# Projecting the second half of the tokens ahead of the expert lists, and moving the first attention loads from ScalarE's queue to SyncE's

## The chip, the cores and the metric

The kernel runs on one core of a Trainium2 chip. The metric is the device time of one execution in microseconds, as the median of several runs. PE is the matrix engine (TensorE), DVE the vector engine, ACT the scalar engine, POOL the general one (GpSimd); SP (SyncE) only issues DMAs. ACT, SP and POOL each issue DMAs into a queue of their own, and all queues are served by 16 DMA engines.

## What is computed

The reference is a model of two layers over 4 sequences of 1024 tokens of width 128. Each layer normalises its input, puts it through an attention and through a mixture of experts, and adds the attention's output times the silu of the experts' output. All times of this text lie between the first layer's attention and the second's:

```python
xn = _layernorm(x, axis=-1)                       # layer 1, x from layer 0
s = _L1_attn_ref(xn, Wq, Wk, Wv, Wo, ...)         # causal, 16 half-heads of 8, difference of two softmaxes
g = _silu(_L1_ffn_ref(xn, router_w, w1, b1, w2, b2))
x = x + s * g

# in _L1_ffn_ref: 8 experts, the two best of each token
topk_logits, topk_idx = jax.lax.top_k(x @ router_w.T, 2)
probs = softmax(topk_logits)
y[e] = gelu(x @ w1[e].T + b1[e]) @ w2[e].T + b2[e]        # 128 -> 256 -> 128
out = sum over the two experts of probs * y[e]
```

## The kernel before

The program has four stages in a row: `token_stage` (layer 0's projections and experts), the attention of layer 0, `routed_stage` (layer 1's projections and experts), and the attention of layer 1. A stage is a block: every engine runs its own list of instructions, in the order in which it is written, and waits on semaphores. An engine enters the next stage when all have finished this one. The change lies in `routed_stage` alone.

**Tiling.** The 4096 tokens are 8 groups of 512 (`GROUPS`), each of 4 tiles of 128; groups 0 to 3 are chunk 0, groups 4 to 7 chunk 1 (`CG` is 4). Tokens are *routed* by chunk: `route(c)` on DVE finds the two best experts of every token and the slot of each in a list sorted by expert, with each expert padded to whole steps of 128 slots. A list has `STEPS` = 39 steps in `QUADS` = 10 quads of four (the last of three). POOL *scatters* the normalised rows of the chunk into the list in DRAM (`xs_dram`) with 32 indirect DMAs of one tile each (L1155). Two scatters, two lists: quads 0 to 9 are the first, 10 to 19 the second.

**A quad of a list.** SP loads its slots into `XS`, a ring of 5 quads (`load_slots`, L1182; from quad 5 on it waits until quad q - 5 has been turned). PE turns it (`turn_slots`, L1338, always one quad ahead), DVE copies the turned slots to `XST` (`slots`, L1491). For each step DVE copies the expert's first matrix to `W` (L1484), PE makes the hidden layer (L1347), ACT its Gelu (L1273), PE the result (L1356) and DVE adds the bias into `Y` (`add_bias`, L1498), three steps behind its own copies of `W`. ACT stores quad q - 2 to `y_dram` during step 2 of quad q (`store_y`, L1238). `Y` is a ring of three quads: the first `add_bias` of quad q, which DVE makes as the last thing ahead of the slots of quad q + 1, waits until the store of quad q - 3 has landed.

**A group's projection.** PE makes q and k (`project_qk`, L1314) and v (`project_v`, L1320) of a group. DVE takes q and k out of PSUM with a clamp (`take`, L1469), and ACT and DVE split them into three bfloat16 parts: ACT rounds the first part (`first_part`, L1221), DVE makes the rest (`second_rest`, L1474), ACT rounds the second part (`second_part`, L1225), DVE makes the third (`third_part`, L1478). ACT copies v (`values`, L1231). SP stores v with one DMA (`store_v`, L1162) and the parts with seven (`store_qk`, L1170 and L1173). `PARTS` and `VA` are rings of two groups, so `first_part(f)` waits until group f - 2 has been stored.

**The order before.** All engines route chunk 0; then groups 0 to 3 are projected beside the first scatter; then chunk 1 is normalised, turned and routed; then the lists start at once, while POOL scatters chunk 1. Groups 4 to 7 are projected inside the first list, one to every second quad (`projected = {1: 4, 3: 5, 5: 6, 7: 7}`), with two banks of PSUM of their own. The 2.6 MB of expert weights are loaded by SP behind the store of group 1 (L1194).

**First loads of attention.** The attention of layer 1 needs keys and values of sequence 0, which are groups 0 and 1. `first_loads_of_attention` loads the values (`VV`, 544 KB, `load_piece` with k = 2) and the two pieces of the keys. A piece is three DMAs of 24, 16 and 8 rows, and a row is 16 KB in one partition:

```python
for s0, parts in KRUNS:                      # (0, 3), (3, 2), (5, 1)
    row = k % 2 * HALF + s0 * DH
    eng.dma_start(to[row:row + parts * DH, b % 2, :, :].rearrange("r p t -> r (p t)"),
                  src[b][0:parts, k % 2].rearrange("s d p t -> s d (p t)"))
```

Before the change ACT issues them after quad 1 of the first list. In the attention stage the same function loads the keys of the next sequence, one piece at a time.

Of the kernel before, what the change touches and what calls it, by code (L numbers as in the profile page):

```python
# [14 lines left out]
P = 128  # L15
# [43 lines left out]
XR = 5  # L59
# [364 lines left out]
def build(nc, ins, out):  # L424
    ctx = ExitStack()
    with ctx:
# [630 lines left out]
        def routed_stage(stage):  # L1057
# [61 lines left out]
            v_v = v_dram[1].rearrange("(g t p) d -> g p t d", t=GT, p=P)  # L1119
            last_quad = STEPS - 4 * (QUADS - 1)  # L1120

            def proj_bank(f, k):
                return bank[:, 2 + k if f < CG else (1, 7, 1)[k], :]

            def quad_size(q):
                return last_quad if q % QUADS == QUADS - 1 else 4
# [8 lines left out]
            def experts_of(engine, c, q):  # L1135
# [3 lines left out]
                                                                     min_val=0, max_val=E - 1,  # L1139
                                                                     skip_runtime_bounds_check_because="a count that is cut at E - 1")  # L1140
                return values

            projected = {1: 4, 3: 5, 5: 6, 7: 7}

            with nc.Block() as block:
                @block.gpsimd
# [11 lines left out]
                @block.sync  # L1158
                def _(sp):
                    def store_v(f):  # L1160
                        sp.wait_ge(v_ready, f + 1)
                        sp.dma_start(v_v[f], VA[:, f % 2, :, :, :].rearrange("p t h d -> p t (h d)")).then_inc(v_stored[f % 2], 16)  # L1162

                    def store_qk(f):
                        b, c = divmod(f, 2)
                        span = slice(c * GROUP, (c + 1) * GROUP)
                        sp.wait_ge(parts_ready, f + 1)
                        for part, s0, ns in QRUNS:
                            for hh in range(2):
                                sp.dma_start(q_dram[b][hh, s0:s0 + ns, :, :, span].rearrange("s d p t -> (d p) s t"),  # L1170
                                             PARTS[hh * HALF:(hh + 1) * HALF, c, part, 0, None, :].broadcast_to([HALF, ns, GROUP]))\
                                  .then_inc(qk_stored[c], 16)
                        sp.dma_start(k_dram[b][:, :, :, :, span].rearrange("s h d p t -> (h d p) s t"), PARTS[:, c, :, 1, :])\  # L1173
                          .then_inc(qk_stored[c], 16)

                    def load_slots(q):
                        c, i = divmod(q, QUADS)
                        sp.wait_ge(scattered[c], 16 * 2 * CT)
                        if q >= XR:
                            sp.wait_ge(xs_psum, q - XR + 1)  # L1180
                        size = quad_size(q)
                        sp.dma_start(XS[:, q % XR, 0:size, :], xs_dram[c].rearrange("(s p) d -> p s d", p=P)[:, 4 * i:4 * i + size, :])\  # L1182
                          .then_inc(xs_in[q % XR], 16)

                    for to, src in loads:
                        sp.dma_start(to, src).then_inc(route_in, 16)
                    load_chunk(sp, 1)
                    sp.wait_ge(v_ones, 1)
                    for f in range(CG):
                        store_v(f)  # L1190
                        store_qk(f)
                        if f == 1:
                            for to, src in expert_loads:
                                sp.dma_start(to, src).then_inc(expert_in, 16)  # L1194
                    for u in range(QR):
                        load_q(1, sp, u)
                    for q in range(CHUNKS * QUADS):
                        load_slots(q)
                        if q - 6 in projected:
                            store_v(projected[q - 6])  # L1200
                            store_qk(projected[q - 6])
                    for c in range(2):
                        sp.wait_ge(v_stored[c], 16 * GROUPS // 2)
                    for c in range(2):
                        sp.wait_ge(qk_stored[c], QKS * (GROUPS // 2))

                @block.scalar
                def _(act):
# [18 lines left out]
                    def values(f):  # L1227
                        act.wait_ge(v_psum, f + 1)
                        if f >= 2:
                            act.wait_ge(v_stored[f % 2], 16 * (f // 2))  # L1230
                        act.activation(VA[:, f % 2, :, :, 0:VD], proj_bank(f, 2).rearrange("p (t h d) -> p t h d", t=GT, d=VD),  # L1231
                                       ACT.Copy).then_inc(v_ready, 1)

                    def store_y(q):
# [2 lines left out]
                        act.wait_ge(y_ready, steps_before(q) + size)  # L1237
                        act.dma_start(y_dram[c].rearrange("(s p) d -> p s d", p=P)[:, 4 * i:4 * i + size, :], Y[:, q % 3, 0:size, :])\  # L1238
                          .then_inc(y_out[q % 3], 16)

                    def first_loads_of_attention():
                        for c in range(2):
                            act.wait_ge(qk_stored[c], QKS)
                            act.wait_ge(v_stored[c], 16)
                        load_piece(1, act, 0, 2)
                        for k in range(2):
                            load_piece(1, act, 0, k)

                    for f in range(CG):
                        turned(f)  # L1250
# [8 lines left out]
                    for f in range(CG, GROUPS):  # L1259
                        turned(f)  # L1260
                    lean_of(1)
                    act.wait_ge(expert_in, 16 * len(expert_loads))
                    for c in range(CHUNKS):
                        act.wait_ge(steps_ready, c + 1)
                        for i in range(QUADS):
                            q = c * QUADS + i
                            for k, e in enumerate(experts_of(mybir.EngineType.Activation, c, i)):
# [7 lines left out]
                                last.then_inc(hid_ready, 1)  # L1275
                                if k == 2 and q >= 2:
                                    store_y(q - 2)
                            if q in projected:
                                first_part(projected[q])
                            if q - 1 in projected:  # L1280
                                values(projected[q - 1])
                                second_part(projected[q - 1])
                            if q == 1:
                                first_loads_of_attention()
                    for q in range(CHUNKS * QUADS - 2, CHUNKS * QUADS):
                        store_y(q)

# [1 line left out]
                def _(pe):  # L1289
# [16 lines left out]
                    def project_qk(f):  # L1306
                        if f:
                            pe.wait_ge(v_ready, f)
                        if f == CG:
                            pe.wait_ge(steps_ready, CHUNKS)  # L1310
                        for k, name in enumerate("qk"):
                            if f:
                                pe.wait_ge(qk_taken, 2 * f - 1 + k)
                            pe.matmul(proj_bank(f, k), w[name, 1], XT[:, f, :], start=True, stop=True).then_inc(qk_psum, 1)  # L1314

                    def project_v(f):
                        if f >= CG:
                            pe.wait_ge(qk_taken, 2 * f + 1)
                        for t in range(GT):
                            last = pe.matmul(proj_bank(f, 2)[:, t * P:(t + 1) * P], XT[:, f, t * P:(t + 1) * P], w["v", 1],  # L1320
                                             start=True, stop=True)
                        last.then_inc(v_psum, 1)

# [50 lines left out]
                    for f in range(CG, GROUPS):  # L1374
                        if f + 1 < GROUPS:
                            turn(f + 1)
                        logits(f)
                    places(1)
                    pe.wait_ge(expert_in, 16 * len(expert_loads))
                    behind = []  # L1380
                    turn_slots(0)
                    for c in range(CHUNKS):
                        pe.wait_ge(steps_ready, c + 1)
                        for i in range(QUADS):
# [3 lines left out]
                            for k, e in enumerate(experts_of(mybir.EngineType.PE, c, i)):  # L1388
# [2 lines left out]
                                if len(behind) == 2:  # L1391
                                    result(*behind.pop(0))
                                behind.append((q, k, s, e))
                            if q in projected:
                                project_qk(projected[q])
                            if q - 1 in projected:
                                project_v(projected[q - 1])
                    for step in behind:
                        result(*step)

# [1 line left out]
                def _(dve):  # L1402
# [61 lines left out]
                    def take(f):  # L1464
                        if f >= 2:
                            dve.wait_ge(p1_ready, f - 1)
                        for k in range(2):
                            dve.wait_ge(qk_psum, 2 * f + k + 1)
                            dve.tensor_scalar(FQ[:, f % 2, k, :], proj_bank(f, k), CLAMP, -CLAMP, ALU.min, ALU.max)\  # L1469
                               .then_inc(qk_taken, 1)  # L1470

                    def second_rest(f):
# [40 lines left out]
                    chunk_normalise(dve, 1)  # L1513
                    dve.drain()
                    route(1)
                    dve.wait_ge(expert_in, 16 * len(expert_loads))
                    behind = []
                    for c in range(CHUNKS):
                        for i in range(QUADS):
                            q = c * QUADS + i  # L1520
                            slots(q)
                            for k, e in enumerate(experts_of(mybir.EngineType.DVE, c, i)):
                                s = step_index(c, 4 * i + k)
                                weights(s, e)
                                if len(behind) == 3:
                                    add_bias(*behind.pop(0))
                                behind.append((q, k, s, e))
                                if q - 1 in projected and k == 0:
                                    take(projected[q - 1])
                                if q - 1 in projected and k == 2:  # L1530
                                    second_rest(projected[q - 1])
                                if q - 2 in projected and k == 2:
                                    third_part(projected[q - 2])
                    for step in behind:
                        add_bias(*step)

# [584 lines left out]
```

## Time and profile before

| what | value |
|---|---|
| median of 3 runs | 1943.1 us (1938.15 to 1947.88) |
| the profiled execution | 1949.2 us, span 1947.3 us |
| routed stage | from 1139.7 to 1366 us of the span |
| first scatter, groups 0 to 3 projected | 1161 to 1197.7 us |
| first list, with groups 4 to 7, beside the second scatter | 1228.5 to 1315.3 us |
| second list | 1315.3 to 1365.7 us |

The span runs from the first to the last instruction; the execution's own time is 1.9 us more. Positions are microseconds from the start of the span. Busy times of engines overlap. "q" behind an engine's name means its sequencer, which issues DMAs; the numbers of such a row are the start of the first issue and the time until the end of the last, and not the transfer. q10 is the DMA queue of ACT, q1 that of SP, q0 that of POOL. PEclk is the clock granted to PE as a share of full speed.

### The profile page before, as it was taken

To read this page: it belongs to the slowest core of one execution; us is meant where nothing else is said; L and a number is where in the kernel's file an instruction comes from. 1 tells how busy PE (TensorE), PEld (TensorE's weight loads), DVE (VectorE), ACT (ScalarE), POOL (GpSimd) and SP (SyncE) were. 2 spreads that over 40 slices of the span, in tenths; PEclk is the share of its full clock that TensorE was granted. 3 is DMA by queue.
4 is the path that set the end of the run, shared out by engine and by line. 5 is a ranking of instruction groups with operands and counts; after the bars stand their busy time and mean duration, and the time that the engine had idled before them with its cause. 6 is when DMAs were issued, how large, how long until landed. Compare 5 with 4: busy or idle time off the path is not lost. (4 is left out here: it accounts for less than half of the span.)

```text
span 1947.3 us, 77969 instructions
## 1 busy us (share of the span) xinstructions
PE 1597.2 (82%) x33422; PEld 1245.4 (64%) x33422; DVE 1295.9 (67%) x1809; ACT 1176.5 (60%) x1532; POOL 1196.5 (61%) x1536
## 2 busy tenths in 40 slices
PE   6888799999999999999999663668678788788786
PEld 4666677778777778877777542568355455455554
DVE  5552768777787777777777534455767776777782
ACT  2332478778777877877777532245366566566565
POOL 4755568987888888898798635500434455445543
PEclk9898799999999999999999875789689898898898
DMA  3355022322232223232212217453121121121100
GB/s 98 100 167 158 24 76 80 98 80 58 95 102 82 70 79 102 72 89 72 78 52 64 81 40 239 130 150 109 53 50 35 43 55 32 41 63 28 30 24 13
DMA packets 190356, 151.53 MB, mean 78 GB/s; under 512 B 93508, under 2 KB 179535, under 8 KB 184511
## 3 DMA queue, kind: packets, MB, share of 16 engines
q1 hardware_dynamic: 162870, 103.80, 18.7%
q10 hardware_dynamic: 20088, 27.00, 4.5%
q0 software_dynamic: 7056, 15.74, 2.7%
q8 instruction: 267, 4.37, 0.9%
q14 instruction: 75, 0.61, 0.1%
HBM read 98.91 MB, written 46.79 MB: 75 GB/s over the span
## 5 line engine op out<-in xcount | busy, mean ns | idle before, releaser
L1847 ACT ACTIVATE a_EX<-bank 128x1024 f32<-128x1024 f32 x624 | 615.8, 1025 | 258.1 <-PE bank L1656 221.4
L1977 DVE TENSOR_TENSOR a_PM<-bank,a_PM 128x1024 f32<-128x1024 f32 x336 | 401.2, 1221 | 130.3 <-PE bank L1656 118.7
L1776 POOL TENSOR_TENSOR a_SN<-a_SN,a_MB 128x1024 f32<-128x1024 f32 x176 | 420.9, 2428 | 46.7 <-DMA a_MB<-m_dram 42.1
L2000 DVE TENSOR_REDUCE a_M<-bank 128x2 f32<-128x1024 f32 (+3 forms) x304 | 339.6, 1164 | 96.6 <-PE bank L1669 62.6
L1940 PE MATMUL bank<-a_EX,VV 128*32 128x128 f32 x9984 | 364.1, 290 | 2.0 <-ACT a_EX L1847 1.4
L1656 PE MATMUL bank<-QS,KS 51*128 51x128 bf16 (+1 forms) x4992 | 237.3, 230 | 92.5 <-DMA QS<-a_MP 25.0
L1940 PEld LDWEIGHTS bank<-a_EX,VV 128*32 128x32 f32 x9984 | 273.4, 116 | 48.3 <-issue 19.1
L1656 PEld LDWEIGHTS bank<-QS,KS 51*128 51x128 bf16 (+1 forms) x4992 | 158.7, 100 | 183.9 <-issue 54.4
L1843 ACT ACTIVATE a_SN<-bank 128x1024 f32<-128x1024 f32 x176 | 176.8, 1025 | 60.1 <-PE bank L1635 57.9
L1635 PE MATMUL bank<-QP,rel_t 112*128 112x32 bf16 x5632 | 197.8, 177 | 3.3 <-issue 3.2
L1851 ACT ACTIVATE a_SN<-a_SN 128x1024 f32<-128x1024 f32 x176 | 184.1, 1058 | 22.0 <-POOL a_SN L1776 21.7
L1635 PEld LDWEIGHTS bank<-QP,rel_t 112*128 112x128 bf16 x5632 | 170.2, 96 | 4.3 <-issue 4.1
L1656 PE MATMUL bank<-QS,KR 48*128 48x128 bf16 (+1 forms) x2688 | 125.5, 226 | 31.7 <-DVE a_PM L1977 14.6
L1630 PE MATMUL bank<-QN,KS 112*128 112x64 bf16 x2816 | 141.3, 193 | 7.2 <-PEq L700 5.7
L1669 PE MATMUL bank<-KS,QS 48*128 48x128 bf16 (+3 forms) x1152 | 118.2, 294 | 29.3 <-DVE a_M L2000 16.4
L1745 POOL DMA_INDIRECT a_XG<-y_dram,KR x64 | 63.1, 985 | 127.4 <-DMA y_dram<-t_Y 91.3
L565 POOL COPY QP<-QS 48x1024 bf16<-48x1024 bf16 x64 | 140.9, 2202 | 0.0
L1656 PEld LDWEIGHTS bank<-QS,KR 48*128 48x128 bf16 (+1 forms) x2688 | 80.5, 98 | 77.0 <-DVE a_PM L1977 32.7
L1984 DVE TENSOR_TENSOR a_PM<-a_SN 128x1024 f32<-128x1024 f32 x64 | 94.3, 1473 | 33.0 <-ACT a_SN L1843 26.7
L1630 PEld LDWEIGHTS bank<-QN,KS 112*128 112x128 bf16 x2816 | 106.5, 98 | 12.6 <-issue 10.4
L1940 PE MATMUL bank<-a_SN,VV 128*32 128x128 f32 x2816 | 106.0, 290 | 4.3 <-ACT a_SN L1851 3.9
L1155 POOL DMA_INDIRECT xs_dram<-KR x64 | 64.8, 1013 | 71.3 <-DVE KR L1456 39.7
(205 smaller groups left out, 2346.7 us busy)
## 6 DMA issues: line engine op xcount, KB each, us to landing
a_MB<-m_dram SPq DMA_DIRECT2D x32, 1024.0 KB, 5.3
QS<-q_dram SPq DMA_DIRECT2D x192, 96.0 KB, 3.0
q_dram<-t_PARTS SPq DMA_DIRECT2D x32, 192.0 KB, 3.1
k_dram<-t_PARTS SPq DMA_DIRECT2D x16, 384.0 KB, 3.6
KS<-k_dram ACTq DMA_DIRECT2D x16, 384.0 KB
QS<-a_MP SPq DMA_DIRECT2D x384, 2.0 KB
xs_dram<-bv SPq DMA_DIRECT2D x26, 192.0 KB, 4.5
t_XS<-xs_dram SPq DMA_DIRECT2D x18, 256.0 KB, 3.7
```

Of the source, the lines that this page charges most:

```text
L565: last = pool.tensor_copy(QP[rows, r, :, :, a], QS[rows, q, :, :, :].rearrange("k p h (q b) -> k q (p h) b", b=2)[:, :, :, a])
L1630: pe.matmul(out_b[:, :, 4 * pair:4 * pair + 4], KS[0:KD, it.u // NB % 2, pair, it.jb * P:(it.jb + 1) * P], QN[:, r, pair, q0:q0 + CQ // 2, ...
L1635: last = pe.matmul(out_b[:, i, :], rel_t[:, y:y + P], QP[:, r, q0 + i, :, :].rearrange("k h a -> k (h a)"), start=False, stop=i == CQ // 2 ...
L1656: last = pe.matmul(bank[:, 2 * it.n + hh, k * P:(k + 1) * P], kblock(hh, rows, it.u, it.jb, pair), QS[hh * HALF:hh * HALF + rows, it.u % Q ...
L1669: last = pe.matmul(bank[:, 2 * it.n + hh, k * width:(k + 1) * width], QS[rows, it.u % QR, p0 + k, hh, :], KS[rows, it.u // NB % 2, p0 + k, ...
L1776: pool.tensor_tensor(near_view(sn), near_view(sn), as_near(MB[:, :, :], it.part), ALU.add)\
L1843: act.activation(near_buffer(u, jb)[:, part, :], src.rearrange("p b c -> p (b c)"), ACT.Copy).then_inc(act_done, 1)
L1847: act.activation(as_banks(EX[:, it.need % ER[layer]], part), by_head, ACT.Exp, scale=SCALE).then_inc(act_done, 1)
L1851: act.activation(sn, sn, ACT.Exp, scale=SCALE).then_inc(nexp_done, 1)
L1940: last = pe.matmul(dst_o, VV[:, u // NB % 2, jb, vo:vo + 32], ex, start=bool(it.first) and h < 4, stop=bool(it.last), skip_group_check=True)
L1977: dve.tensor_tensor(pm, mb.rearrange("p hh (k i) -> p hh k i", k=4), pm, ALU.max).then_inc(max_used, 1)
L2000: dve.tensor_reduce(target.rearrange("p (hh k) -> p hh k", hh=2)[:, :, p0:p0 + g], mb[:, :, 0:g * width].rearrange("p hh (k j) -> p hh k j ...
```

## The change

Groups 4 to 7 are projected by the same loop as groups 0 to 3, behind the second routing and ahead of the first list, on all engines; nothing of them is left inside the list, and they use the PSUM banks that the first four groups use. SP stores group 4, issues the first five slot loads, then stores groups 5 to 7 and goes on with the slot loads. The first loads of attention are taken from ACT, where they stood behind quad 1, and issued by SP behind the slot load of quad 10, which waits until quad 5 has been turned. PE waits for all takes and value copies before it turns the first slots. The number of instructions of each kind stays as it is. The diff, cut:

```diff
@@ routed_stage @@
-            def proj_bank(f, k):
-                return bank[:, 2 + k if f < CG else (1, 7, 1)[k], :]
+            def proj_bank(k):
+                return bank[:, 2 + k, :]
...
-            projected = {1: 4, 3: 5, 5: 6, 7: 7}
...
@@ block.sync @@
+                    def first_loads_of_attention():
+                        for c in range(2):
+                            sp.wait_ge(qk_stored[c], QKS)
+                            sp.wait_ge(v_stored[c], 16)
+                        load_piece(1, sp, 0, 2)
+                        for k in range(2):
+                            load_piece(1, sp, 0, k)
...
                     for u in range(QR):
                         load_q(1, sp, u)
-                    for q in range(CHUNKS * QUADS):
+                    store_v(CG)
+                    store_qk(CG)
+                    for q in range(XR):
                         load_slots(q)
-                        if q - 6 in projected:
-                            store_v(projected[q - 6])
-                            store_qk(projected[q - 6])
+                    for f in range(CG + 1, GROUPS):
+                        store_v(f)
+                        store_qk(f)
+                    for q in range(XR, CHUNKS * QUADS):
+                        load_slots(q)
+                        if q == 2 * XR:
+                            first_loads_of_attention()
...
@@ block.scalar @@
-                    def first_loads_of_attention():
-                        for c in range(2):
-                            act.wait_ge(qk_stored[c], QKS)
-                            act.wait_ge(v_stored[c], 16)
-                        load_piece(1, act, 0, 2)
-                        for k in range(2):
-                            load_piece(1, act, 0, k)
...
                     lean_of(1)
+                    for f in range(CG, GROUPS):
+                        values(f)
+                        first_part(f)
+                        if f > CG:
+                            second_part(f - 1)
+                    second_part(GROUPS - 1)
                     act.wait_ge(expert_in, 16 * len(expert_loads))
...
-                            if q in projected:
-                                first_part(projected[q])
-                            if q - 1 in projected:
-                                values(projected[q - 1])
-                                second_part(projected[q - 1])
-                            if q == 1:
-                                first_loads_of_attention()
...
@@ block.tensor @@
                     def project_qk(f):
                         if f:
                             pe.wait_ge(v_ready, f)
-                        if f == CG:
-                            pe.wait_ge(steps_ready, CHUNKS)
...
                     def project_v(f):
-                        if f >= CG:
-                            pe.wait_ge(qk_taken, 2 * f + 1)
...
                     places(1)
+                    for f in range(CG, GROUPS):
+                        project_qk(f)
+                        project_v(f)
+                    pe.wait_ge(qk_taken, 2 * GROUPS)
+                    pe.wait_ge(v_ready, GROUPS)
                     pe.wait_ge(expert_in, 16 * len(expert_loads))
...
-                            if q in projected:
-                                project_qk(projected[q])
-                            if q - 1 in projected:
-                                project_v(projected[q - 1])
...
@@ block.vector @@
                     route(1)
+                    for f in range(CG, GROUPS):
+                        take(f)
+                        if f > CG:
+                            third_part(f - 1)
+                        second_rest(f)
+                    third_part(GROUPS - 1)
                     dve.wait_ge(expert_in, 16 * len(expert_loads))
...
-                                if q - 1 in projected and k == 0:
-                                    take(projected[q - 1])
-                                if q - 1 in projected and k == 2:
-                                    second_rest(projected[q - 1])
-                                if q - 2 in projected and k == 2:
-                                    third_part(projected[q - 2])
```

## Rows read from the trace of the kernel before

**Rows 1.** the page's first part, busy time of each engine

```profile
PE 1597.2 (82%) x33422; PEld 1245.4 (64%) x33422; DVE 1295.9 (67%) x1809; ACT 1176.5 (60%) x1532; POOL 1196.5 (61%) x1536
```

**Rows 2.** busy time by stretch: PE, PEld, DVE, ACT, POOL; PEclk, DMA share, GB/s

```profile
1161.00:1197.70 36.70, 12.74 (x36) 7.61 (x36) 14.47 (x17) 9.68 (x11) 28.47 (x28) 0.64 0.58 179
...
1228.50:1315.30 86.80, 60.50 (x391) 53.99 (x391) 38.66 (x102) 34.34 (x91) 30.56 (x32) 0.82 0.50 148
1315.30:1365.70 50.40, 44.49 (x355) 40.98 (x355) 25.14 (x92) 24.54 (x78) 0.00 (x0) 1.00 0.40 112
```

**Rows 3.** timeline of DVE: start, duration, instruction, idle time before

```profile
1160.98 1.27 DVE L1469 TENSOR_SCALAR t_FQ<-bank 128x512 f32<-128x512 f32 x2
...
1196.51 1.22 DVE L1478 TENSOR_TENSOR t_PARTS<-t_FR,t_PARTS 128x1024 bf16<-128x1024 f32 x1 [1.12 <-ACT t_PARTS L1225]
...
1228.55 0.69 DVE L1491 COPY t_XST<-bank 128x512 f32<-128x512 f32 x1
...
1235.07 0.68 DVE L1491 COPY t_XST<-bank 128x512 f32<-128x512 f32 x1
...
1289.64 0.68 DVE L1491 COPY t_XST<-bank 128x512 f32<-128x512 f32 x1
...
1302.71 0.68 DVE L1491 COPY t_XST<-bank 128x512 f32<-128x512 f32 x1
...
1315.31 0.68 DVE L1491 COPY t_XST<-bank 128x512 f32<-128x512 f32 x1
...
1359.19 0.55 DVE L1491 COPY t_XST<-bank 128x384 f32<-128x384 f32 x1
```

**Rows 4.** the chain of waits: start, duration, what

```profile
1249.86 26.03 DMA y_dram<-t_Y
...
1365.70 2.04 DMA y_dram<-t_Y
```

**Rows 5.** timeline of ACT, DMA issues beside the first list

```profile
1243.47 4.28 ACTq L598 DMA_DIRECT2D KS<-k_dram  x6
```

**Rows 6.** a piece of keys later: its issue, its queue in 1400:1404, 1406:1408

```profile
1393.59 2.65 ACTq L598 DMA_DIRECT2D KS<-k_dram  x3
...
q10 hardware_dynamic: 20, 0.26, 15.6%
...
q10 hardware_dynamic: 8, 0.07, 7.9%
```

**Rows 7.** DMA issues in 1250:1256, 1290:1310, 1316:1366; last, us to landing

```profile
v_dram<-t_VA SPq DMA_DIRECT2D x1, 272.0 KB, 19.6
...
v_dram<-t_VA SPq DMA_DIRECT2D x1, 272.0 KB, 2.9
...
y_dram<-t_Y ACTq DMA_DIRECT2D x10, 256.0 KB, 2.3
```

**Rows 8.** timeline of SP and ACT beside the first scatter

```profile
1176.99 0.52 SPq L1162 DMA_DIRECT2D v_dram<-t_VA  x1
...
1179.50 1.06 ACT L1221 ACTIVATE t_PARTS<-t_FQ 128x1024 bf16<-128x1024 f32 x1 [8.15 <-DMA k_dram<-t_PARTS]
...
1182.78 4.14 SPq L1170 DMA_DIRECT2D q_dram<-t_PARTS  x6
...
1191.00 1.06 ACT L1221 ACTIVATE t_PARTS<-t_FQ 128x1024 bf16<-128x1024 f32 x1 [9.02 <-DMA k_dram<-t_PARTS]
```

**Rows 9.** timeline of one quad of the second list

```profile
1330.03 0.68 DVE L1491 COPY t_XST<-bank 128x512 f32<-128x512 f32 x1
...
1331.56 0.36 SPq L1182 DMA_DIRECT2D t_XS<-xs_dram  x1
...
1334.61 0.37 ACTq L1238 DMA_DIRECT2D y_dram<-t_Y  x1
1334.65 0.29 DVE L1498 TENSOR_TENSOR t_Y<-bank,t_b 128x128 f32<-128x128 f32 x1 [0.48 <-PE bank L1356]
```

**Rows 10.** timeline of PE, group 0's q and k

```profile
1150.02 3.56 PE L1314 MATMUL bank<-t_XT,KR 128*128 128x512 f32 x4
```

More of the change, by code:

```diff
@@ L1230, in values @@
                             act.wait_ge(v_stored[f % 2], 16 * (f // 2))
-                        act.activation(VA[:, f % 2, :, :, 0:VD], proj_bank(f, 2).rearrange("p (t h d) -> p t h d", t=GT, d=VD),
+                        act.activation(VA[:, f % 2, :, :, 0:VD], proj_bank(2).rearrange("p (t h d) -> p t h d", t=GT, d=VD),
                                        ACT.Copy).then_inc(v_ready, 1)
@@ L1313, in project_qk @@
                                 pe.wait_ge(qk_taken, 2 * f - 1 + k)
-                            pe.matmul(proj_bank(f, k), w[name, 1], XT[:, f, :], start=True, stop=True).then_inc(qk_psum, 1)
+                            pe.matmul(proj_bank(k), w[name, 1], XT[:, f, :], start=True, stop=True).then_inc(qk_psum, 1)
                     def project_v(f):
-                        if f >= CG:
-                            pe.wait_ge(qk_taken, 2 * f + 1)
                         for t in range(GT):
-                            last = pe.matmul(proj_bank(f, 2)[:, t * P:(t + 1) * P], XT[:, f, t * P:(t + 1) * P], w["v", 1],
+                            last = pe.matmul(proj_bank(2)[:, t * P:(t + 1) * P], XT[:, f, t * P:(t + 1) * P], w["v", 1],
                                              start=True, stop=True)
@@ L1468, in take @@
                             dve.wait_ge(qk_psum, 2 * f + k + 1)
-                            dve.tensor_scalar(FQ[:, f % 2, k, :], proj_bank(f, k), CLAMP, -CLAMP, ALU.min, ALU.max)\
+                            dve.tensor_scalar(FQ[:, f % 2, k, :], proj_bank(k), CLAMP, -CLAMP, ALU.min, ALU.max)\
                                .then_inc(qk_taken, 1)
```

## The prediction

> **What bounds the kernel now.** I read the page first. It says that PE is busy 82% of the span [rows 1], an average over stages with different limits. The change touches only the routed stage between the two attention layers, so I asked for the engines' busy time in its parts [rows 2]. The reader is to see three things there. Beside the first scatter (1161 to 1197.7) no engine is busy for even half of the time, POOL's scatter apart: a chain of waits sets the pace. In the first list with groups 4 to 7 inside (1228.5 to 1315.3, 86.8 us) PE is busy for 60.5 us. In the second list alone (1315.3 to 1365.7, 50.4 us, the same 39 steps) PE is busy for 44.5 us at the full clock: it bounds that stretch. So the first list carries some 37 us beyond its own work, and the question is what they are.
>
> Next I read DVE's copies of the turned slots, one for each quad (L1491), as the clock of the list [rows 3]. The second list copies quad 10 at 1315.31 and quad 19 at 1359.19: 43.9 us for nine quads, 4.88 each. From 1289.64 to 1302.71 the first list takes 13.1 us for two quads that also carry one group, against 9.8: a group interleaved costs 3.3 us, four of them 13. The rest, about 24 us, lies between quads 2 and 4. There the chain of waits has one piece of 26.03 us, a store to y_dram [rows 4], at whose end DVE goes on with a bias add. Ahead of it on the same queue ACT had issued VV and six KS loads (4.28 us of issuing, [rows 5]), in which ACT made no activations. So 13 + 24 = 37 us.
>
> **What the stall is.** KS loads are slow by themselves. In the attention stage, with nearly nothing else on the DMA engines, one piece (three loads) is issued at 1393.59 and its queue is still moving in 1406:1408, with only 15.6% and then 7.9% of the 16 engines at work: one to three engines carry it, 14 us a piece [rows 6]. The first loads have two pieces, so 28 us; in the stage itself the y store behind them landed at 1275.89, 32.4 us after the first KS issue at 1243.47 [rows 4, 5]. And they hold up the other queue: the v_dram store that SP issued at 1254.9 took 19.6 us to land, where a later one takes 2.9 [rows 7]. This is the row on which my forecast hangs, because the change puts the same loads on SP's queue in the middle of the list and leaves the y stores on ACT's.
>
> The Trainium skill (DMA: Bandwidth & Descriptors, "Why a DMA increments its semaphore by 16 and not by 1") says that a DMA runs on the largest k up to 16 that divides the slowest dimension of both sides; for the KS loads, whose source has 3, 2 or 8 there, an estimate from it is 3, 2 and 8 engines. The trace agrees with few engines.
>
> **The change, part by part.** I write B for the start of the first list, the copy of quad 0; in the kernel before it is 1228.55.
>
> *Groups 4 to 7 ahead of the list.* The same loop ran for groups 0 to 3 beside the first scatter: DVE's first take starts at 1160.98, its last third part ends at 1197.73, 36.75 us [rows 3]. It is bound by the two PARTS buffers: ACT waits 8.15 and 9.02 us until the stores of groups 0 and 1 have landed [rows 8]. Groups 4 and 5 find their buffers free as 0 and 1 did, group 6 waits for the store of 4 and group 7 for that of 5, beside the second scatter, so I take the same 36.75. SP issues five slot loads between the stores of groups 4 and 5; issuing one takes 0.36 us in [rows 9], and in the first pass SP had nothing to issue from 1177.5 until 1182.78 [rows 8], so the five are hidden even at 1 us each. Group 4's projection starts on PE only after the counts of the second routing, where group 0's was done well ahead; its two matmul pairs take 3.56 us [rows 10] and the values follow, so I add 1 us (bounds 0 and 3). DVE must finish the last third part before the list. B = 1228.55 + 36.75 + 1 = 1266.3. PE, ACT and POOL are idle often enough for this; POOL's second scatter runs unchanged beside it and ends before the second list needs it.
>
> *The first list without groups.* Quad 0 takes 6.5 us (1228.55 to 1235.07, cold clock and the table of Gelu), eight quads 8 x 4.88 = 39.0, the three-step quad 9 3.7: 49.2. *The second list* is untouched: 1315.31 until the last y store at 1365.70, 50.4 [rows 3, 4]. Sum: 1266.3 + 49.2 + 50.4 = 1365.9, against 1365.70. Taking out the 37 us of interleaving and stall pays exactly for the 37 us in front, and nothing is gained before the moved loads are counted.
>
> *The first loads on SP.* SP issues them after load_slots(10), which waits until quad 5 has been turned. In the undisturbed list the slot load follows the copy of its quad by 1.5 us (copy 1330.03, issue 1331.56, [rows 9]), so SP reaches them at B + 6.5 + 14.6 + 1.5 = B + 22.6, and KS starts at B + 23.5. It is done 28 to 32.4 us later: B + 51.5 to B + 56, I take B + 54. ACT issues the y store of quad q - 2 some 4.6 us after the copy of quad q (1334.61), and DVE needs it to have landed at its add just ahead of the copy of quad q + 2 (the add at 1334.65 is such a one) [rows 9]. Normally it lands in 2.3 us [rows 7] with 3 us to spare. The store of quad 2 is issued at B + 25.6, beside KS, and wanted at B + 30.7. At the price of the v_dram row it lands at B + 45. DVE stands at the bias add; behind it in DVE's order wait the slot copy of quad 6 and all W copies, and PE waits for those. After one more quad DVE wants the store of quad 3, which is queued behind that of quad 2 beside KS and lands when KS ends, at B + 54; undisturbed it was wanted at B + 35.6. Loss 18.4 us, and about 1 us for restarting with a clock that has fallen (the old stall's list had a granted clock of 0.82 in the mean, the second list 1.00, [rows 2]): 19.5. After B + 54 nothing is left of it: slots 11 come behind KS on SP's queue, but are wanted only at B + 50 + 19. If the loads delayed nobody the term would be 0; if the store of quad 2 landed only when KS ends (up to B + 56) it would be 25 + 1.
>
> ACT loses nothing now by issuing the loads (the 4.28 us are in the 24 us already taken out); on SP the same issuing hides, since its ring has four quads loaded. The attention stage starts at the end of the list in both, since its first gather waits for the last y store.
>
> Sum: + 0.2 + 19.5 = + 19.7 us. Against the profiled execution, 1949.2 us (span 1947.3), that is 1969; the median of the three runs is 6.1 lower, 1943.1, and the forecast for it is 1963.
>
> The skill (same page, "Queues, rings and completion order") says that a DMA engine goes round its queues packet by packet, and that a packet holds some 9 to 17 descriptors. By that rule a y store, with 32 rows of 512 bytes on an engine, would wait for two to four packets of KS and not for 32. The v_dram row speaks against it.
>
> **Rivals.** *A, the y stores pass the KS loads* (packets of many rows, or the v_dram store was held up by something else, as the scatter and two y stores ran beside it). Then only SP's own queue suffers: slots 11 land with the end of KS at B + 51.5 to B + 56 and are wanted at B + 50, which costs 1.5 to 6, say 4: 1943.1 + 0.2 + 4 = 1947. For it speaks that the second scatter was still running then, in the new order it isn't; against it, 19.6 us on another queue than that of KS.
>
> *B, the store of quad 2 gets nothing until KS ends*: + 26, 1969. The long wait of the y store behind KS speaks for it, but there it was the same queue.
>
> *C, faster.* The pass in front is shorter than the first, because the 2.5 MB of expert weights aren't loaded beside it, and the loads delay nobody. Its place is ACT's wait for the PARTS stores, 17.2 us in all [rows 8]. If half of that went, and nothing stalled: 1943.1 + 0.2 - 8.6 = 1935; it decides once more than 10 of the 17 us go. Against it: the weights were issued after the store for which ACT waited last.
>
> *D, a longer pass in front* by 5 us or more, from the slot loads between the stores, on top of the forecast: 1968 and up.
>
> **How the numbers follow.** Chances: forecast 0.52 (1957 to 1967 by itself), A 0.20, B 0.18, C 0.05, D 0.05. What a measurement of this kernel can tell from no change is about 0.5%, 9.7 us. Slower by more: forecast, B and D, 0.75; same: A, 0.20; faster 0.05. The range goes from A's 1947 to B with 2 us for the pass, 1971.
>
> **What would show it.** The last third part of group 7 ends near 1266 on the old time scale. Then XST copies follow each other at 4.88 us until quad 5; DVE stands some 14 us at the bias add for y_dram, shortly again a quad later, and y stores take near 20 us to land while KS moves. The last y store is issued near 1385. It is wrong if y stores beside KS land in 2 to 4 us, if PE then waits for slots 11 instead, or if the pass in front takes clearly more or less than 37 us.

## The result

| | us |
|---|---|
| before, median of 10 runs | 1946.88 (1938.15 to 1957.64) |
| after, median of 10 runs | 1968.22 (1960.07 to 1975.37) |
| ratio after to before | 1.0106, 95% interval 1.0079 to 1.0133 |
| the profiled execution of after | 1972.07, span 1970.2, clock 0.90 |

Slower by 1.1% (15 to 26 us), about twice the 0.5% that counts as a difference. The forecast was + 19.7 us; the medians differ by 21.3. The ten runs of the kernel before have a median 3.8 us above the three that the forecast started from, so the 1968.22 itself lies above the 1957 to 1967 that was given to the forecast.

The page of the kernel after shows the same work for every engine as [rows 1]: nothing was added, only put elsewhere.

```profile
PE 1599.1 (81%) x33422; PEld 1243.7 (63%) x33422; DVE 1301.5 (66%) x1809; ACT 1176.7 (60%) x1532; POOL 1206.6 (61%) x1536
```

The answer to [rows 2], the stretches of the kernel after (same columns): groups 4 to 7, quads 0 to 5, the stop, and the rest of the lists.

```profile
1230.20:1264.50 34.30, 11.84 (x45) 6.86 (x43) 14.29 (x17) 10.51 (x12) 26.68 (x26) 0.70 0.66 190
1264.50:1290.80 26.30, 23.56 (x169) 21.63 (x170) 12.06 (x43) 13.07 (x39) 6.80 (x7) 0.88 0.69 199
1290.80:1315.50 24.70, 5.06 (x41) 4.50 (x40) 2.52 (x11) 3.14 (x10) 0.00 (x0) 0.72 0.34 100
1315.50:1386.50 71.00, 63.96 (x490) 59.22 (x490) 34.73 (x126) 33.84 (x108) 0.00 (x0) 0.95 0.28 82
```

In the third stretch, 24.7 us long, PE works for 5.06. Where the time went stands in DVE's timeline (start, duration, instruction, idle time before and its releaser), which answers to [rows 3]:

```profile
1285.97 0.68 DVE L1491 COPY t_XST<-bank 128x512 f32<-128x512 f32 x1
...
1290.80 0.68 DVE L1491 COPY t_XST<-bank 128x512 f32<-128x512 f32 x1
...
1315.25 0.29 DVE L1498 TENSOR_TENSOR t_Y<-bank,t_b 128x128 f32<-128x128 f32 x1 [20.09 <-DMA y_dram<-t_Y]
1315.46 0.68 DVE L1491 COPY t_XST<-bank 128x512 f32<-128x512 f32 x1
...
1322.73 0.68 DVE L1491 COPY t_XST<-bank 128x512 f32<-128x512 f32 x1
...
1327.67 0.69 DVE L1491 COPY t_XST<-bank 128x512 f32<-128x512 f32 x1 [0.17 <-PE bank L1346]
...
1379.99 0.55 DVE L1491 COPY t_XST<-bank 128x384 f32<-128x384 f32 x1
```

Quads 4 and 5 stand 4.83 us apart; quad 6 comes 24.66 after quad 5, and DVE waited 20.09 of it at the bias add, for a store to y_dram. Quad 7 comes 7.27 after quad 6, and from quad 8 on it is 4.9 again. So there is one stop of 24.66 - 4.85 = 19.8 us, and 2.4 us for the restart.

SP's queue at that point, and the chain of waits (start, duration, what), which answers to [rows 4, 5]; the longest pieces of the stretch in front are in it too:

```profile
1288.06 0.36 SPq L592 DMA_DIRECT2D VV<-v_dram  x1
1288.46 4.18 SPq L598 DMA_DIRECT2D KS<-k_dram  x6
1292.76 25.06 SPq L1180 DMA_DIRECT2D t_XS<-xs_dram  x2
```

```profile
1230.16 1.30 DVE t_FQ L1469 x2
...
1242.73 4.02 DMA k_dram<-t_PARTS
...
1254.32 3.50 DMA k_dram<-t_PARTS
...
1264.51 0.69 DVE t_XST L1491
...
1290.28 24.77 DMA y_dram<-t_Y
...
1386.52 2.04 DMA y_dram<-t_Y
```

The y store, issued by ACT 1.8 us after the first KS load on SP's queue, landed 24.77 us later. The stage ends 1386.52 - 1365.70 = 20.8 us later than in [rows 4]; 1.6 of them were there when its first take began (1230.16, against quad 0 at 1228.55), so the change itself cost 19.2 in this execution. The span differs by 22.9: 1.6 ahead, 19.2 here, and 2.1 in the attention layer behind, whose work is the same.

### The profile page after: what moved, and what is told of

Its sections match the earlier page's. It is cut to its first block and busy times, and to the rows that moved or that the text cites. A ratio compares the mean times of both kernels' runs of the same rounds, so it can differ in the third digit from the quotient of the medians.

```text
span 1970.2 us, 77970 instructions
## 1 busy us (share of the span) xinstructions
PE 1599.1 (81%) x33422; PEld 1243.7 (63%) x33422; DVE 1301.5 (66%) x1809; ACT 1176.7 (60%) x1532; POOL 1206.6 (61%) x1536
## 5 line engine op out<-in xcount | busy, mean ns | idle before, releaser
L1669 PE MATMUL bank<-KS,QS 48*128 48x128 bf16 (+3 forms) x1152 | 118.5, 294 | 30.7 <-DVE a_M L2000 17.9
L1984 DVE TENSOR_TENSOR a_PM<-a_SN 128x1024 f32<-128x1024 f32 x64 | 100.2, 1565 | 32.1 <-ACT a_SN L1843 25.8
```

The costliest lines, as they stand in the source:

```text
L1669: last = pe.matmul(bank[:, 2 * it.n + hh, k * width:(k + 1) * width], QS[rows, it.u % QR, p0 + k, hh, :], KS[rows, it.u // NB % 2, p0 + k, ...
```

## The experiments

Each ratio is to the kernel before, timed beside it on the same chip. Its median was 1958.13 us beside e1 to e4, 1961.59 beside e5 and m1 to m3, and 1951.22 beside e7 to e9 and m4, so times from different groups are not compared directly. Where no ratio is given there was one run.

### Undoing the move of the loads: e1, e2

`e1`, the kernel after with the first loads issued by SP right behind load_q, long before the lists:

```diff
                     for u in range(QR):
                         load_q(1, sp, u)
+                    first_loads_of_attention()
                     store_v(CG)
...
-                        if q == 2 * XR:
-                            first_loads_of_attention()
```

> The changed kernel with its first attention loads issued by SP right behind the query loads, while chunk 1 is being turned and routed and no store is in flight. My theory (the slow key loads hold up the y stores; a stall of about 20 us plus 2 of restart): the stall goes, nothing takes its place, 22 us less than the changed kernel, ratio to the kernel before 1.000 (0.997 to 1.004). Rival (the loss is the projection pass in front of the list, the stall only stands where time was to spare): stays at 1.010.

Measured: median 1950.56, ratio 0.9985 [0.9951, 1.0019]. DVE's timeline across the place of the stop, quads 5 to 7:

```profile
1288.86 0.68 DVE L1490 COPY t_XST<-bank 128x512 f32<-128x512 f32 x1
...
1293.69 0.68 DVE L1490 COPY t_XST<-bank 128x512 f32<-128x512 f32 x1
...
1298.54 0.68 DVE L1490 COPY t_XST<-bank 128x512 f32<-128x512 f32 x1
```

4.83 and 4.85: no stop. The same bytes, moved when no ring of Y depends on a store, cost nothing, and the rest of the change is worth nothing either way within the interval, which reaches from - 0.5 to + 0.2%. This is the sum of the prediction without its stall term.

`e2`, the kernel after with the loads back on ACT's queue behind quad 1:

```diff
+                            if q == 1:
+                                first_loads_of_attention()   # ACT's queue, as before
```

> The changed kernel with the first loads back on ACT behind quad 1, as before the change; groups 4 to 7 stay in front of the list. My theory: the queue doesn't matter, the key loads hold the y stores up wherever they stand in a list; the stall comes back between quads 2 and 4 with some 24 us, as in the kernel before, so 2 to 4 us above the changed kernel, ratio 1.012. Rival (SP's queue is the wrong place, ACT's was better): clearly below the changed kernel.

Measured: 1974.81, ratio 1.0084 [1.0055, 1.0112], below the 1.012 that was expected and not apart from the 1.0106 of the kernel after. From the chain:

```profile
1286.46 22.75 DMA y_dram<-t_Y
```

A store of 22.75 us, one quad at 8.5 and one at 21.5 in place of 4.85: 20.4 us in all. On which of the two queues the loads are makes no difference that these runs resolve; beside the y stores they stop the list.

### Only the loads moved, in the kernel before: e4, e5

`e4`: SP issues them behind the slot load of quad 4; `e5`: behind that of quad 10, as in the kernel after. Nothing else differs from the kernel before, the groups stay between the quads:

```diff
                     for q in range(CHUNKS * QUADS):
                         load_slots(q)
+                        if q == XR - 1:        # e5: if q == 2 * XR
+                            first_loads_of_attention()
```

> The kernel before with one part alone: the first loads go to SP behind the slot load of quad 4, some 30 us ahead of the first y store; groups 4 to 7 stay inside the first list. My theory: the 24 us between quads 2 and 4 go and nothing new waits, ratio 0.988 (0.985 to 0.991), faster than both kernels. Against the variant of the changed kernel with early loads it shows what moving the projections costs by itself: 37 - 13, some 22 us. Rival (the stall of the kernel before came from the scatter beside it): ratio 1.00.

> The kernel before with the first loads alone moved to where the change has them, SP's queue behind the slot load of quad 10; groups 4 to 7 stay inside the first list. My theory: ACT's 4 us and the stall between quads 2 and 4 go, and one of some 20 us comes behind quad 5; ratio 0.998 to 1.002 to the kernel before, 1.2% above the variant with the loads early. Rival (the stall in the changed kernel needs the order of the projections too): about 0.988.

Measured: e4 1938.12, ratio 0.9879 [0.9833, 0.9926]; e5 1954.0, ratio 0.9967 [0.9938, 0.9996]. e4's lists run from 1242.81 to its last y store at 1356.42:

```profile
1242.81 0.69 DVE L1491 COPY t_XST<-bank 128x512 f32<-128x512 f32 x1
...
1249.34 0.68 DVE L1491 COPY t_XST<-bank 128x512 f32<-128x512 f32 x1
...
1349.92 0.55 DVE L1491 COPY t_XST<-bank 128x384 f32<-128x384 f32 x1
```

That is 113.6 us, against 137.15 in the kernel before [rows 3, 4]: the whole stall of 24 us is gone. In e1, also without a stop, the same stretch with the groups in front took 1362.46 - 1229.16 = 133.3 (its first take starts at 1229.16). So the groups between the quads cost some 20 us less than the pass in front. What the change gained by taking the groups out it had to pay again and more; before, the stall hid this.

e5 kept one stop, but not behind quad 5, where it was expected: it stands between quads 10 and 11, whose copies are 24.35 us apart. SP could issue the slot load of quad 10 only at 1280.84, when the second scatter had ended, and the first loads behind it. Now both queues are held; DVE's wait and the piece of the chain:

```profile
1310.25 0.29 DVE L1498 TENSOR_TENSOR t_Y<-bank,t_b 128x128 f32<-128x128 f32 x1 [15.44 <-DMA y_dram<-t_Y]
```

```profile
1285.91 25.74 DMA t_XS<-xs_dram
```

The slot load behind the KS loads on SP's queue took 25.74 us, and the chain goes through it and not through the y store. The list, 132.0 us from its start to its last y store, is 5 us shorter than before; the ratio lies just below the expected 0.998 to 1.002. The stop did not need the new order of the projections, which was the rival there.

### What holds the y store: e3, e7, e8

`e3`: the six first KS loads, whose source has 3, 2 or 1 parts of 8 rows, as twelve of 8 rows:

```diff
-                for s0, parts in KRUNS:
+                for s0, parts in [(s0 + j, 1) for s0, n in KRUNS for j in range(n)]:
+                    first = KPART[s0]
...
-                                  src[b][0:parts, k % 2]...
+                                  src[b][first:first + parts, k % 2]...
```

> The changed kernel with the two key pieces of the first loads issued as twelve loads of 8 rows and not as six of 24, 16 and 8; place, queue and bytes are the same. My theory (few DMA engines carry the key loads): 8 engines carry 12 rows each, where two carried 34, so the keys are in after some 10 to 12 us and not 26; the store of quad 2 lands 8 to 10 us after its issue, the stall shrinks to about 5 us, 16 us below the changed kernel, ratio 1.002. Rival (the bytes beside the stores hold them up, not their spread): the same stall of 20 us, ratio 1.010.

Measured: 1974.29, ratio 1.0073 [1.0048, 1.0098]. One stop again; chain:

```profile
1304.40 20.29 DMA y_dram<-t_Y
```

Quad 6 came 20.17 us after quad 5, a stop of 15.3 where 5 was expected. How the first queue moved during the stop, in the kernel after (12 us from 1300) and in e3 (12 us from 1310): packets, MB, share of the 16 engines:

```profile
q1 hardware_dynamic: 85, 0.74, 14.7%
```

```profile
q1 hardware_dynamic: 167, 1.06, 45.6%
```

14.7% of 16 is 2.4 engines, which carry 62 GB/s, some 26 each; 45.6% is 7.3 engines, and they carry 88 GB/s, only 12 each. The spread took place, but each engine moved at half the pace. The Trainium skill (DMA: Bandwidth & Descriptors, "Why a DMA increments its semaphore by 16 and not by 1") has loads run on the largest k up to 16 that divides the slowest dimensions; the trace agrees, with 2.4 and 7.3 engines busy in the mean. So the number of engines alone doesn't set how long KS takes. The same two lines give the time of one row of 16 KB: 14.7% of 16 engines for 12 us over 45 rows (0.74 MB) is 0.63 us a row, and 45.6% over 65 rows is 1.35.

How the y store moves beside them shows in the kernel after in 1307:1314, a part of the stop, by queue (q10 carries the y store):

```profile
q1 hardware_dynamic: 24, 0.36, 12.0%
q10 hardware_dynamic: 25, 0.01, 0.6%
```

The 0.36 MB are 22 rows of KS. In the time of these 22 rows the y store moved 25 of its rows of 512 bytes, 3 to 5 packets of q10 in each of the seven microseconds. So it isn't shut out while KS moves: it gets about one small row for each row of 16 KB. An estimate from it, with the 32 rows an engine that the prediction counts, is 32 x 0.63 = 20 us, most of the 24.77.

`e7`: the kernel after with the burst cut in two, k = 0 behind the slot load of quad 10, k = 1 behind that of quad 14:

```diff
-                        for k in range(2):
-                            load_piece(1, sp, 0, k)
+                        load_piece(1, sp, 0, 0)
...
+                        if q == 2 * XR + 4:
+                            load_piece(1, sp, 0, 1)
```

> Kernel after with the burst cut in two: VV and the first three of the six KS loads (k = 0) stay behind the slot load of quad 10, the other three (k = 1) are issued behind the slot load of quad 14, about 20 us later. In the kernel after, the six took about 26 us and the quads stopped once for 19.8 us. Theory (the KS bytes go over the last three engines at a fixed rate, and the y store waits behind them on these engines): each half takes 12 to 13 us and the y store issued beside it lands after about 11; the ring of three Y buffers covers about 9 us, so each half costs 1 to 4 us and its restart of 2, together about 8 us instead of 22, ratio to the kernel before about 1.003. Rival (a y store beside such loads is held for a fixed time near 20 us, however many bytes): two stalls of near 20 us, ratio above 1.015. Rival (the engines are held by the VV load or by a single wait, not by the bytes): one stall of 20 us as in the kernel after, ratio 1.010.

Measured: 1973.85, ratio 1.0112 [1.0091, 1.0132]: where 1.003 was expected. DVE at the two bursts, and the first of the two stores in the chain:

```profile
1297.80 0.68 DVE L1492 COPY t_XST<-bank 128x512 f32<-128x512 f32 x1
...
1312.11 0.68 DVE L1492 COPY t_XST<-bank 128x512 f32<-128x512 f32 x1
...
1332.52 0.68 DVE L1492 COPY t_XST<-bank 128x512 f32<-128x512 f32 x1
...
1346.55 0.68 DVE L1492 COPY t_XST<-bank 128x512 f32<-128x512 f32 x1
```

```profile
1297.28 14.43 DMA y_dram<-t_Y
```

Half the bytes hold the store for 14.43 us instead of 24.77: the time grows with the bytes (10.3 us per 0.79 MB and 4 us beside, from these two points), and the rivals fall: a fixed time near 20, and a stop that is due to VV or a single wait. But two stops of 9.5 and 9.2 us are as dear as one of 19.8. My error was the cover: 24.77 - 19.8 and 14.43 - 9.5 both leave 5 us, one quad, which is what the prediction had (issued at B + 25.6, wanted at B + 30.7); the expectation of e7 counted 9.

`e8`: e3 with each row of 16 KB also cut into two loads of 8 KB, 24 loads:

```diff
+                    for at in [slice(0, half), slice(half, 2 * half)]:
+                        eng.dma_start(to[row:row + parts * DH, b % 2, at, :]...,
+                                      src[b][first:first + parts, k % 2, :, at]...)
```

> The kernel of the spread loads (twelve KS loads of 8 rows in place of six) with each row of 16 KB cut in two loads of 8 KB: 24 loads of 8 rows by 8 KB, the same bytes into the same places. There the stall was 15.4 us and the y store beside them landed 20.3 us after its issue, though the extra loads of 8 rows by 8 KB into the QN buffer let a y store land in 5.2. Theory 1 (the length of the row counts): the 24 loads move about 1.57 MB at the rate of the QN loads, 12 to 14 us, their issue alone takes about 8; the y store lands in 5 to 12, the stall falls to 0 to 4 us, ratio near 0.999 to 1.002. Theory 2 (the place in KS, or the VV load beside them, counts, or simply the bytes): stall about 15 us as before, ratio about 1.007.

Measured: 1966.72, ratio 1.0072 [1.0038, 1.0106]. Two stops, DVE's waits:

```profile
1296.77 0.29 DVE L1502 TENSOR_TENSOR t_Y<-bank,t_b 128x128 f32<-128x128 f32 x1 [3.56 <-DMA y_dram<-t_Y]
...
1311.21 0.29 DVE L1502 TENSOR_TENSOR t_Y<-bank,t_b 128x128 f32<-128x128 f32 x1 [8.88 <-DMA y_dram<-t_Y]
```

The quads took 8.6, 14.4 and 7.5 us in place of 4.85, 16 us in all, as theory 2 had it. The length of a row isn't the cause.

### The same bytes to another place: m1 to m4

These are e1 (first loads early, no stop) with extra loads from k_dram at the slot load of quad 10, into buffers that nothing reads there. `m1`: twelve loads of 8 rows by 8 KB, each into 8 neighbouring partitions; `m2`: each into 8 partitions 14 apart; `m3`: all 96 rows as one load; `m4`: m1, and the other halves of the rows into a second buffer, 24 loads:

```diff
+                        if q == 2 * XR:
+                            for i in range(12):
+                                keys = k_dram[i // 6][i % 3, i // 3 % 2].rearrange("d p t -> d (p t)")[:, 0:4096]
+                                sp.dma_start(unused[8 * i:8 * i + 8, :], keys).then_inc(dum, 16)   # m2: unused[i:i + 99:14, :]
```

> The changed kernel with early first loads, and behind the slot load of quad 10 twelve extra loads of 8 rows of 8 KB (0.79 MB of keys) into 96 neighbouring partitions of an unused buffer. They measure the transfer: the twelve loads of 8 rows of 16 KB took some 20 us on 8 engines, 78 GB/s. If what limits them is the bytes that go at one time into 8 neighbouring partitions, or the reading of these rows: some 10 us again, and a y store beside them lands in about 10.

> The same twelve extra loads of the same 8 rows of 8 KB each, but each goes to 8 partitions that lie 14 apart. Theory of the writing side (neighbouring partitions share a way in): clearly faster than the ones into neighbours, some 5 us, nearer to 20 GB/s for each of 8 engines. Theory of the reading side (rows of keys in DRAM): the same as into neighbours.

> The same extra bytes in one load of 96 rows of 8 KB into 96 partitions, which all 16 engines can share. Writing side or number of engines: 3 to 4 us, and the y store beside it lands within 5 us, no stall. Reading side: 10 us again.

> The kernel with the twelve extra loads of 8 rows by 8 KB, with twelve more such loads of the second halves of the same rows into another unused buffer: 1.57 MB in 24 loads, as many bytes as the six KS loads, and no VV load beside them. Twelve loads moved 0.79 MB within about 7 us, let the y store land in 5.2 us and cost about 0.6 us. Theory 1 (row length): 24 loads take 12 to 14 us, and the y store lands in 5 to 9. Theory 2 (bytes in one burst: what piles up in the engines beyond some amount holds the y store): the y store lands in 12 to 18 us and a stall of 5 to 12 us appears. Time near 1951 or near 1960.

Measured (one time each): 1951.02, 1958.05, 1949.96 and 1959.6. DMA issues with the us from issue to landing, one line each of m1, m2 and m3:

```profile
y_dram<-t_Y ACTq DMA_DIRECT2D x1, 256.0 KB, 5.2
```

```profile
y_dram<-t_Y ACTq DMA_DIRECT2D x1, 256.0 KB, 3.2
```

```profile
QN<-k_dram SPq DMA_DIRECT2D x1, 768.0 KB, 5.7
```

And m4, its longest y store in the chain, and its first queue in 6 us from 1294:

```profile
1299.30 6.98 DMA y_dram<-t_Y
```

```profile
q1 hardware_dynamic: 213, 0.88, 43.0%
```

0.79 MB as one load landed in 5.7 us, and 1.57 MB as 24 loads went at 147 GB/s on 6.9 engines, 21 GB/s each. The y stores beside them took 5.5 and 7.0 us; the quads 5.5 and 6.9, a loss of 2.7 us in all. That is e8 in count and size of the loads, at a sixth of its price. (The time of m4, 1959.6, is the one that the theory of bytes in one burst named; but it is one run, its list began 5.3 us later than e1's, 1268.76 against 1263.44, and the quads are the better measure.) So neither the bytes in one burst nor the reading of rows of k_dram in itself nor neighbouring partitions hold the y stores; m1 and m2 gave no sign of it either (both my theories there expected 10 us or more for m1).

What differs between e8 and m4, and stays open: the destination (KS, where half of the rows begin at partition 64, against two buffers from partition 0), the source (the first loads read the same 6 blocks of 8 rows up to three times, part 0 for three of the six places; m4 reads 12 blocks, each half once), and the VV load, which m4 doesn't have beside it. The VV load alone landed in 3.8 us in the kernel after. Which of the first two it is was not tried.

### The better kernel: e9

`e9` is e4 with the 24 loads of e8.

> The kernel before with the first loads issued by SP behind the slot load of quad 4 (ratio 0.988), its KS loads cut into 24 loads of 8 rows by 8 KB. In that place nothing waited for a y store, so little is left to gain: 0.988 to 0.990 if early loads hide wholly; higher, to 0.995, if the issue of 24 loads on SP (about 8 us) delays the slot loads behind it or the scatter beside it; lower than 0.985 only if the KS loads had still held the slot loads of quads 5 and 6.

Measured: 1932.38, ratio 0.9908 [0.9879, 0.9937]; e4 had 0.9879 [0.9833, 0.9926]. Its lists took 1343.84 - 1230.70 = 113.1 us against 113.6 in e4: cutting the loads adds nothing where nothing waits for them. Both beat the two kernels of the study; e4, with one edit, is the one to take: 1.2% faster than the kernel before and some 2.2% faster than the one after (0.9879 / 1.0106).

## Why the prediction came out

*The pass in front*: forecast 37.75 us, measured 34.35 (1230.16 to 1264.51). Its limit was as told, ACT's wait for the PARTS stores, but it was shorter. Timeline of ACT in the kernel after:

```profile
1246.77 1.06 ACT L1233 ACTIVATE t_PARTS<-t_FQ 128x1024 bf16<-128x1024 f32 x1 [8.31 <-DMA k_dram<-t_PARTS]
...
1257.85 1.06 ACT L1233 ACTIVATE t_PARTS<-t_FQ 128x1024 bf16<-128x1024 f32 x1 [4.82 <-DMA k_dram<-t_PARTS]
```

8.31 and 4.82 against 8.15 and 9.02 [rows 8]: 4 of 17 us went, in the place that rival C named, not the more than 10 that C needed. Whether it was the expert weights, which C named, no run shows.

*The lists without groups*: first 49.2 and second 50.4 forecast; measured 1336.71 - 1264.51 = 72.2, 23.0 more than forecast, and 1386.52 - 1336.71 = 49.8. In e1, without a stop, the first list took 49.2.

*The stall*: forecast 18.4 + 1, measured 19.8 + 2.4; another 0.8 is spread over the other quads, 0.6 of it the quad of three steps, 4.30 us for the 3.7 of the forecast. The mechanism is the one forecast: the y store of quad 2 on ACT's queue, held by the KS loads on SP's, DVE at the bias add, PE without slots behind it. The form was different. I took 19.6 us for the store's landing from the v_dram row [rows 7], and a second short wait for the store of quad 3 until KS ends at B + 54. In the trace the store of quad 2 (issued at B + 25.8) waits to the end of KS at B + 50.5 and there is no second wait. In time this is rival B, whose store lands only when KS ends (though not for its reason, as the store does move rows meanwhile), with KS done 3.5 us earlier than I had it. That the term came within 3.5 us of the forecast is in part luck: its mechanism of one long and one short wait did not occur. Undoing the move shows that the stall is all of the loss: e1 has 0.9985 and no stop.

*The sum*: 0.2 - 3.4 + (23.0 - 19.5) + 19.5 - 0.6 = 19.2, the measured 19.2. The forecast's 19.7 holds two errors of opposite sign, the pass by 3.4 too long and the stall by 3.5 too small, so that the sum is nearer than its terms.

*The packet rule*: the prediction worked out from it (the Trainium skill, DMA: Bandwidth & Descriptors, "Queues, rings and completion order") that a y store would wait for two to four packets of KS and not for 32, and took that for a short wait. That working is wrong. If a packet holds 9 to 17 rows of 16 KB, two to four packets are 18 to 68 rows, and all of KS is 34 rows on its busiest engine, as the expectation of e3 counts; so the rule too lets the y store land only near the end of KS, and the 24.77 us do not speak against it. What the trace shows otherwise is the grain: 25 rows of the store beside 22 of KS, spread evenly over the seven microseconds, about one for one, and no turns of 9 to 17 rows.

*What the prediction left out*: it took the 37 us of the first list as one sum, 13 for the groups and 24 for the stall. That is right, but only 13 of them belong to the order of the groups; a change that moves the loads alone (e4) gets the 24, and pays nothing for it.

## What to carry to other kernels

Before an order is rebuilt, split the lost time by its causes and try the cheap one alone: here one moved call, ahead of the list and not in it, gave 1.2%, and the rebuilt order with the move inside the list cost 1.1%. A ring of buffers hides a slow store for as long as it has free buffers beyond those in use, here some 5 us; bulk loads that hold the stores for longer belong where no such ring runs, on whatever queue, and cutting them in pieces that each outlast the cover gains nothing. A pass that waits for its own stores is cheaper between other work than in front of it, even beside a scatter.

## What the runs showed of the hardware

- A load on one queue can hold a store on another nearly to its own end: 24.77 us for a store that takes 2.3 alone.
- Two queues share an engine row by row: 25 rows of 512 bytes went beside 22 rows of 16 KB in 7 us (kernel after, 1307:1314).
- More engines, less each: 26 GB/s an engine on 3, 12 on 8 (e3), for the same bytes between the same places; in m4 21 on 7 for others.
- 8 rows into neighbouring partitions were issued in 0.36 us each (m1, 4.36 for twelve), into partitions 14 apart in 0.65 (m2, 7.82 for twelve), and the y stores beside them took 5.2 and 3.2 us, each in one run.
